# Token stage of an early-fusion block: the reciprocal of the norm in two halves, one behind each of two gates

## The edit

The reciprocal of a norm becomes two instructions of half the columns. `norms` now returns pairs of a norm and a half. In a regular tile the first half (columns 0 to 223) stands behind gate 6 on DVE, and the second half, followed by `normed`, behind gate 7, instead of both behind gate 6. In a late tile the first half stands behind gate 7 and the second half with `normed` behind gate 8. The text piece gets its two halves (64 columns each) directly one behind the other, and they now stand ahead of the k rotation of unit 0, since the norms of a unit are written ahead of its rotations. The last norm, behind the last tile, also has two halves in a row. `rstd_ready` now counts two for each norm.

```diff
         def norms(n, u):
 
-            if n >= 1 and u == 3 + late(n):
-                return [POST_OF[n - 1]]
-            return [text_post(n)] if late(n) and u == 0 else []
+            if n >= 1 and u - late(n) in (3, 4):
+                return [(POST_OF[n - 1], u - late(n) - 3)]
+            return [(text_post(n), 0), (text_post(n), 1)] if late(n) and u == 0 else []
...
-                    act.wait_ge(rstd_ready, m)
+                    act.wait_ge(rstd_ready, 2 * m)
...
+        def reciprocal(dve, m, a, b):
+            dve.wait_ge(std_ready, m + 1)
+            nc.vector.reciprocal(rstd[:, a:b], std[:, a:b]).then_inc(rstd_ready, 1)
+
         def vector_stage(dve, m, stage):
             _, t0, w, _ = POST[m]
             if stage == 1:
-                dve.wait_ge(std_ready, m + 1)
-                nc.vector.reciprocal(rstd[:, 0:w], std[:, 0:w]).then_inc(rstd_ready, 1)
-                dve.wait_ge(rstd_ready, m + 1)
+                reciprocal(dve, m, w // 2, w)
+                dve.wait_ge(rstd_ready, 2 * m + 2)
...
+                        for m, half in norms(n, u):
+                            if half == 0:
+                                reciprocal(dve, m, 0, POST[m][2] // 2)
+                            else:
+                                vector_stage(dve, m, 1)
                         for m, stage in posts(n, u):
                             if stage >= 2:
                                 vector_stage(dve, m, stage)
-                        for m in norms(n, u):
-                            vector_stage(dve, m, 1)
                 take_up_tile(NT - 1)
                 vector_stage(dve, POST_OF[NT - 2], 3)
+                reciprocal(dve, len(POST) - 1, 0, CT // 2)
```

## The computation

```python
t = _unfold3x3(x)
h1 = relu(t @ W1 + b1)
s = sigmoid(h1 @ W2 + b2)
out = (t * s) @ W3 + b3                          # tokens, then concatenated with txt
normed = (h - mean(h)) / sqrt(var(h) + 1e-5)     # over 64 channels
q = normed @ Wq.T; k = normed @ Wk.T; v = normed @ Wv.T
q = q * cos + _rotate_half(q) * sin              # k likewise
```

## Where the time went without the edit

| | us |
|---|---|
| runs | 5119.72, 5121.56, 5126.37 |
| median | 5121.56 |
| profiled execution | 5121.87 |
| its span, first to last instruction | 5120.3 |
| token stage within it | about 0 to 765 |

### One profiled run, no edit

How to read it: one execution, slowest core, us unless ns; L and a number is a source line. 1 busy time by engine, 2 the same in 40 slices (tenths; PEclk the granted TensorE clock), 3 DMA queues, 4 the chain that set the end, 5 groups by cost and what they waited for, 6 DMA issues and landing times. The chain is left out here.

```text
span 5120.3 us, 108154 instructions
## 1 busy us (share of the span) xinstructions
PE 4427.8 (86%) x42924; PEld 1534.1 (30%) x42924; DVE 3914.3 (76%) x4567; ACT 3520.9 (69%) x7159; POOL 592.9 (12%) x1086
## 2 busy tenths in 40 slices
PE   8888874999999889999998999999899999956366
PEld 2333321333333323333332333333233333311122
DVE  3444446899899879989997998999799899954511
ACT  4444440888888778888887888888788788832133
POOL 1222220100110010010001101100100010012100
PEclk9999985999999999999998999999899999977688
DMA  4333322000100010010001001000100100024233
GB/s 126 97 101 92 97 78 71 20 8 6 38 10 6 8 38 8 6 36 10 8 6 38 10 6 35 10 8 6 38 8 8 33 13 7 7 84 143 64 101 104
DMA packets 178692, 203.94 MB, mean 40 GB/s; under 512 B 55372, under 2 KB 138620, under 8 KB 177916
## 3 DMA queue, kind: packets, MB, share of 16 engines
q1 hardware_dynamic: 175444, 192.19, 13.7%
q10 hardware_dynamic: 2736, 4.76, 0.3%
HBM read 116.96 MB, written 79.02 MB: 38 GB/s over the span
## 5 line engine op out<-in xcount | busy, mean ns | idle before, releaser
L883 DVE TENSOR_REDUCE part_max<-max_scores 128x2 f32<-128x1024 f32 (+3 forms) x3096 | 3228.2, 1101 | 372.6 <-PE max_scores L841 270.3
L1011 ACT ACTIVATE probs<-scores 128x512 f32<-128x512 f32 (+4 forms) x6272 | 2997.7, 538 | 548.3 <-PE scores L1041 439.6
L1065 PE MATMUL out_acc<-probs,v_keys 128*32 128x256 f32 (+2 forms) x23424 | 1790.5, 378 | 0.0
L841 PE MATMUL max_scores<-k_rows,q_rows 48*128 48x512 bf16 (+5 forms) x6416 | 1148.3, 370 | 186.0 <-DVE part_max L883 116.0
L1041 PE MATMUL scores<-q_rows,k_rows 50*128 50x512 bf16 (+4 forms) x6272 | 1216.1, 354 | 92.1 <-ACT probs L1011 44.1
L991 POOL TENSOR_SCALAR_AFFINE_SELECT probs<-probs 128x256 f32<-128x256 f32 (+1 forms) x832 | 334.5, 402 | 3422.5 <-ACT probs L1011 3420.6
L841 PEld LDWEIGHTS max_scores<-k_rows,q_rows 48*128 48x128 bf16 (+1 forms) x6416 | 303.1, 94 | 1298.9 <-DVE part_max L883 762.9
L1065 PEld LDWEIGHTS out_acc<-probs,v_keys 128*32 128x32 f32 x23424 | 463.2, 108 | 736.5 <-issue 622.9
L1041 PEld LDWEIGHTS scores<-q_rows,k_rows 50*128 50x128 bf16 x6272 | 469.8, 94 | 435.2 <-ACT probs L1011 226.2
L570 ACT ACTIVATE gate<-gate_ps,b_sb 128x448 f32<-128x448 f32 x252 | 148.1, 631 | 285.9 <-PE gate_ps L483 265.3
L848 PE MATMUL max_scores<-masks_sb 64*128 64x128 bf16 (+2 forms) x3424 | 220.1, 207 | 0.0
(11 more groups left out here) (122 smaller groups left out, 2239.4 us busy)
## 6 DMA issues: line engine op xcount, KB each, us to landing
q_terms_dram<-q_st SPq DMA_DIRECT2D x168, 112.0 KB
q_rows<-q_terms_dram SPq DMA_DIRECT2D x180, 96.0 KB, 2.2
v_keys<-v_blocks_dram SPq DMA_DIRECT2D x18, 832.0 KB, 9.5
v_blocks_dram<-v_st SPq DMA_DIRECT2D x24, 512.0 KB, 3.5
x_taps<-in_x SPq DMA_DIRECT2D x96, 116.0 KB, 2.9
k_rows<-k_terms_dram SPq DMA_DIRECT2D x36, 306.0 KB, 7.1
k_terms_dram<-k_st SPq DMA_DIRECT2D x168, 56.0 KB
h_dram<-h SPq DMA_DIRECT2D x28, 224.0 KB, 2.0
```

The lines of the kernel that those rows point to most:

```text
L841: last = nc.tensor.matmul(max_scores[to:to + m, n % M_RING, v, 0:keys], q_rows[rows, g, p, q0:q0 + m], k_rows[rows, (u // BU) % STEP_B, g, ...
L883: nc.vector.tensor_reduce(part_max[0:m, u % 2, i, :, p, c], max_scores[0:m, n % M_RING, :, 0:keys], AX_X, ALU.max).then_inc(max_used, 1)
L1011: nc.scalar.activation(probs[0:keys, k % P_RING, s, o:width[t]], scores[0:keys, (GH * k + s) % S_RING, o:width[t]], ACT.Exp, scale=float(H ...
L1065: last = nc.tensor.matmul(out_acc[VW * s:VW * s + VW, lo:hi], v_keys[0:keys, u // BU, g, j, v * VW:(v + 1) * VW], probs[0:keys, k % P_RING ...
```

## Expected

PE sets the pace, waiting for gate 7 behind DVE's reciprocal. 15.2 + 1.0 - 2.4 - 0.8 - 0.1 = 12.9 us, plus 11.6 for the clock, makes 24.5 off 5121.87: 5097 us, range 5091 to 5111.

## On the chip

Change in run time: -0.51%.

The changed kernel takes 5095.20 us in the median of five runs (5094.25 to 5098.34), against 5120.19 for the kernel before, measured five times beside it. The ratio is 0.9949, with an interval of 0.9935 to 0.9964: faster by 0.5%, or 25 us. The prediction was 5097, in a range of 5091 to 5111.

What follows compares the result with a forecast made beforehand.

Steps and rivals of the forecast that it cites:

- Cost of a half: Reciprocal of 224 columns on DVE: 1.55 us, from 6.23 ns a column and 0.157 us fixed; bounds 1.47 and 1.65.
- Regular tiles: Gate 7 earlier alone gives 2.07 us a tile; a new 1.29 us q-product pause leaves 0.69; 22 tiles, 15.2 us.
- Restart of PE: A start after a pause costs PE some 0.09 us more, counted on the q products of regular tiles.
- Boundaries on DVE: Independent instructions start 0.09 us ahead of the previous end; by the skill page's rule about 2 us would come off.
- Last norm in the loop: At the norm from 727.24, the 1.31 us wait at gate 7 goes; gain 1.0 us, 0.5 to 1.3.
- Late tiles: Four tiles where `normed` comes later: pause of 2.50 becomes 3.11, losing 0.61 us each, 2.4 us in all.
- Text pieces: Norm ahead of the k rotation makes text q products wait for `proj_ps`: 0.2 us lost each, 0.8 in all.
- The clock: All seven low stretches of PE's clock behind regular norms go, 1.65 us each, 11.6 us; late tiles keep theirs.
- the 1.78 row: First tile's single 1.78 us pause at gate 7, window at clock 1.00; taken as nearest to the new pauses.
- that the clock stays as it was: Rival: low stretches remain, only 12.9 us gained, 5109 us; chance 0.17 for 5104 to 5112.
- that the wait only moves: Rival: `normed` holds the q products for all that gate 7 gains, 5115 to 5124 us; chance 0.08.
- The slower one: Rival: a low stretch after each regular tile's two pauses, 24.8 us lost against 12.9 won, 5133 us; chance 0.05.

Runs made afterwards that it cites:

- the series of pauses: Memset on DVE lengthening PE's pauses: 512 or 832 columns added to the whole norm behind gate 7, 1100 to the changed kernel; 5117.55, 5127.2, 5131.48 us.

## Afterwards

### Why the prediction was right

The time came out 2 us below the forecast. That the two lie so close is partly luck: the token stage gained 28.6 us where 24.5 was worked out, and 3.6 us of it did not show in the medians. Step by step:

- **Cost of a half:** worked out 1.55 us, measured 1.542 to 1.55. The fixed part of a second instruction is as small as read from the two forms.
- **Regular tiles:** gate 7 usable at 2.13 worked out, 2.08 measured; q products 4.27 and 4.20; the next product 5.96 and 5.90; so 0.75 us for a tile and not 0.69. The 0.06 is gate 7 itself: the next instruction starts 0.48 behind it, not 0.54 as behind gate 6. The new pause at the q products, which keeps two thirds of the 2.07 from being gained, is where it was expected: 1.10 us, where 1.29 was counted. Most of that difference is a way of counting: the 1.29 starts 0.85 behind the start of the gate-7 pair, the 1.10 of the profile at its end, 1.02 behind it.
- **Restart of PE:** the 0.09 was read from the 0.85 of the L511 pair against 0.76. That pair takes 0.85 without a pause too, so the reading is wrong; but the q products did take 1.70 (232.06 to 233.76) instead of 1.60, so the term held.
- **Boundaries on DVE:** independent instructions still start ahead of the end of the one before, the gate-7 multiplication at 229.32 against 229.41. The prediction set "The DRAIN you can't avoid" of the page "VectorE: DVE Perf Modes" of the Trainium skill against this, but that section also says that a next operation which isn't held starts earlier; so it takes nothing off the sum, and the trace agrees.
- **Nothing behind it took the gain:** PE's small waits of 0.30 to 0.59 us for `h0`, `token_ps` and the value copies are the same in the timelines of both kernels, and no new one stands beside them.
- **Last norm in the loop:** worked out 1.0, measured 2.4. This term came out larger because the kernel before had two low stretches in a row there (18.68 us from this norm to the last, against 16.25), which isn't so each time: the kernel with the split alone had one in the same place and took 17.01. The changed kernel had none in its first profile and one in its second, at 15.92, so whether a stretch stands there changes from run to run; the pause of 2.19 us ahead of it is unchanged. Against the 17.01 the gain is 0.8 to 1.1, about what was worked out.
- **Late tiles:** 0.61 each worked out; 0.64 by the windows and 0.57 by the experiment that undoes it. Right, and it is the part of the change that should not have been made.
- **Text pieces:** worked out 0.2 each, measured 0.09. The k rotation does go behind the norm, but PE waits less for its place in `proj_ps`: from the start of the text q products to the next product it takes 0.72 us (291.34 to 292.06), where it took 0.65. The late tile's unit 0 in the changed kernel:

```profile
289.24 0.96 DVE L345 RECIPROCAL rstd<-std 128x64 f32<-128x64 f32 x2 [0.49 <-ACT std L333]
...
290.98 0.61 DVE L363 TENSOR_TENSOR rot<-proj_ps,sin_sb 64x448 f32<-64x448 f32 x1
...
291.34 0.79 PE L307 MATMUL proj_ps<-normed,wq_sb 128*128 128x128 f32 x4
```

- **The clock:** all seven regular stretches gone, 11.6 us, as forecast. The choice of the 1.78 row as the nearest was thin, one case; the series of pauses bears it out: at 1.27 in all none in 63 tiles, at 1.53 none in 21, at 1.78 none in two first tiles, at 1.99 one in the only case, at 2.02 five in 21. By the rule of the page "TensorE: Matmul & The Clock Gate" of the Trainium skill ("Why this matters for your kernels") none of these pauses should bring the clock down; the runs show that pauses from about 2 us on did (the single 1.99, and 5 of 21 at 2.02), in part of the tiles.
- **Rivals:** that the clock stays as it was (5109) and that the wait only moves (5115 or more) are ruled out by the windows. The slower one, that two small pauses are worse than one, needs larger pauses than the change makes; with 1.32 and 1.10 they did bring stretches, in 5 of 21 tiles, no more than 2.28 in one piece with 7.
- **What is not explained:** the token stage got 28.6 us shorter and the medians 25.0 apart. The difference lies in the attention, 1.9 us in the two profiles, and in the runs' own spread.

The prediction took the split as it stood and didn't ask whether it was needed. It was not: moving gate 7 ahead of the whole reciprocal gives the same tile, and placing the reciprocal ahead of gate 6, in time that the rows already showed as idle, gives 54 us more.

### What to carry to other kernels

A long instruction on an engine that isn't the bound still costs what is queued behind it: look first for idle time of that engine ahead of the place, between when the operand is ready and when the next urgent item comes, and move the whole instruction there before cutting it. When a cut is made, follow both consumers; here the second one gave back two thirds of what the first gained. Read the granted clock by window beside each pause of PE: a pause of 2.3 us cost 2.3 us and, in a third of the cases, 1.65 more.

### What the runs showed of the hardware

- A low stretch of PE's clock costs about 1.65 us among full-width products (25.33 against 23.68, 25.07 against 23.42, 25.40 against 23.76; the extremes are 1.53, 25.29 against 23.76, and 1.70, 25.39 against 23.69), and 1.3 for the second of two in a row in a late tile (25.91 against 24.58). There the clock is already low from 482.5, while PE waits until 483.1.
- Pauses close together seem to add up for it: 1.32 and 1.10 with 1.02 us of products between (216.02 to 217.04) brought low stretches in 5 of 21 tiles, one pause of 1.53 in none of 21; one profile each.
- A multiplication on DVE (gate 7) took 1.46 us instead of 0.62 in the kernel with the reciprocal one gate earlier. It started at 236.49, and POOL's subtraction ran from 236.44 to 237.48; in the changed kernel gate 7 started level with POOL's other subtraction, took 0.56, and POOL's took 1.43 instead of 1.02. So where they start together one of the two is longer, and in both cases it is the one that started second. In the timeline of POOL, first of the kernel with the reciprocal earlier, then of the changed one, then of the kernel before:

```profile
236.44 1.04 POOL L410 TENSOR_TENSOR q_st<-rest,q_st 128x448 bf16<-128x448 f32 x1 [1.37 <-ACT q_st L341]
```

```profile
229.33 1.43 POOL L410 TENSOR_TENSOR k_st<-rest,k_st 64x448 bf16<-64x448 f32 x1
```

```profile
211.39 1.02 POOL L407 TENSOR_TENSOR k_st<-rest,k_st 64x448 bf16<-64x448 f32 x1
```

The reciprocal showed nothing of this: in the kernel before it took 2.95 us from 209.91 on the earlier trace rows, with the last of these lines beside it, and 2.94 to 2.95 elsewhere. This is read from the traces; no run took POOL's work away to show it.
